# A scan layer's pieces for the next image, moved between a step's scan and its product with C

## The edit

In each step the pieces, and the addition of D*x for the first head (`skip_term(0)`), stand between the scan and the product with C. A piece that stood ahead of step i's first product now stands in step i - 1, so ahead of the product with C of that step. `skip_term(0)` stays in step 10.

```diff
                     if scan:
                         for i in range(STEPS):
                             h, s = divmod(i, S)
-                            run(prep, PREPARE_DVE.count(i))
-                            if i == S + 2:
-                                skip_term(0)
                             dve.wait_ge(sem("db_spread"), i + 1)
                             tt(dbx[:, i % 2, :], ps[:, 2 * HALF:4 * HALF], xp[:, mine, h, :],
                                ALU.mult).then_inc(sem("db_used"), 1)
@@
                             nc.vector.tensor_tensor_scan(states[:, i % 2, :], ps[:, 0:2 * HALF], dbx[:, i % 2, :], 0.0,
                                                          ALU.mult, ALU.add).then_inc(sem("da_used"), 1)
                             dve.wait_ge(sem("da_used"), i + 1)
+                            run(prep, PREPARE_DVE.count(i + 1))
+                            if i == S + 2:
+                                skip_term(0)
                             dve.wait_ge(sem("c_spread"), i + 1)
                             if i >= 2:
                                 dve.wait_ge(sem("summed"), i - 1)
```

## What the kernel has to compute

```python
def _selective_scan(x, dt, A, Bt, Ct, D):
    # x:(B,H,Dh,N) dt:(B,H,N) A:(H,S) Bt,Ct:(B,H,S,N) D:(H,) -> y:(B,H,Dh,N)
    dA = jnp.exp(dt[:, :, None, :] * A[None, :, :, None])
    dB = dt[:, :, None, :] * Bt
    def step(h, inp):
        dA_t, dB_t, x_t, C_t = inp
        h = dA_t[:, :, None, :] * h + dB_t[:, :, None, :] * x_t[..., None]
        return h, jnp.einsum('bhds,bhs->bhd', h, C_t)
    ...
    return jnp.moveaxis(ys, 0, -1) + D[None, :, None, None] * x

xz = silu(in_proj_w @ gn(x) + in_proj_b); x_ssm, res, gate = split(xz, 3)
xf = silu(depthwise_conv3(x_ssm) + dw_b)          # along the points
dt, Bt, Ct = parts of dbc_w @ xf + dbc_b          # dt through softplus
y = unpermute(_selective_scan(permute(xf), permute(dt), A, permute(Bt), permute(Ct), D))
x = x + silu(out_proj_w @ (y * silu(gate) + res) + out_proj_b)
```

## Baseline

| | |
|---|---|
| time, median of 3 runs | 5949.06 us (5909.21 to 5951.7) |
| span of the profiled execution | 5921.8 us |
| PE busy in the span | 5032.9 us (85%) |
| DVE busy in the span | 3610.3 us (61%) |
| ACT busy in the span | 1856.8 us (31%) |
| POOL busy in the span | 1464.4 us (25%) |

### Its profile

How to read it: one execution, slowest core, us unless ns; L and a number is a source line. 1 busy time by engine, 2 the same in 40 slices (tenths; PEclk the granted TensorE clock), 3 DMA queues, 4 the chain that set the end, 5 groups by cost and what they waited for, 6 DMA issues and landing times. The chain is left out here.

```text
span 5921.8 us, 79668 instructions
## 1 busy us (share of the span) xinstructions
PE 5032.9 (85%) x30592; PEld 2727.3 (46%) x30592; DVE 3610.3 (61%) x4317; ACT 1856.8 (31%) x2899; POOL 1464.4 (25%) x1828
## 2 busy tenths in 40 slices
PE   4877877876999799997998995999999967986987
PEld 2333333324777677766776772222222233232222
DVE  6888878885666566653222223767677765653764
ACT  2222222202222122210000003667677743641750
POOL 0222222230000000002001002555555543442540
PEclk7888888867999899998999997889799887777987
DMA  1000000001000000002211216889899968857962
GB/s 30 15 15 22 22 22 22 15 15 72 15 15 8 22 1 14 15 19 100 68 61 65 75 50 153 205 196 211 181 219 216 210 171 174 185 121 137 215 172 92
DMA packets 272018, 538.25 MB, mean 91 GB/s; under 512 B 167976, under 2 KB 169576, under 8 KB 264728
## 3 DMA queue, kind: packets, MB, share of 16 engines
q1 hardware_dynamic: 271640, 533.13, 36.3%
HBM read 419.75 MB, written 113.25 MB: 90 GB/s over the span
## 5 line engine op out<-in xcount | busy, mean ns | idle before, releaser
L1436 POOL TENSOR_SCALAR g_kw<-g_kw 128x512 f32<-128x512 f32 x1536 | 947.0, 641 | 904.3 <-ACT g_kw L1422 666.3
L1422 ACT ACTIVATE g_vw<-ps,l_index 128x512 f32<-128x512 f32 x1536 | 970.0, 685 | 409.5 <-PE ps L1478 409.4
L1455 DVE SCALAR_TENSOR_TENSOR g_prod<-g_vw,ps 128x1024 f32<-128x1024 f32 x768 | 902.7, 1217 | 271.4 <-PE ps L1493 270.8
L1296 PE MATMUL ps<-o_pad,o_ow 128*128 128x512 f32 x3456 | 851.8, 408 | 8.4 <-DVE o_pad L822 7.7
L1478 PE MATMUL ps<-g_coord,l_spread 80*128 80x512 f32 x1920 | 743.2, 489 | 125.2 <-DMA g_coord<-coords 125.1
L1093 PE MATMUL ps<-l_pair,l_w 128*128 128x512 f32 x3072 | 779.8, 403 | 0.0
L1478 PEld LDWEIGHTS ps<-g_coord,l_spread 80*128 80x128 f32 x1920 | 343.2, 213 | 906.3 <-ACT g_vw L1422 679.6
L1296 PEld LDWEIGHTS ps<-o_pad,o_ow 128*128 128x128 f32 x3456 | 656.8, 191 | 197.9 <-DVE o_pad L822 7.9
L1093 PEld LDWEIGHTS ps<-l_pair,l_w 128*128 128x128 f32 x3072 | 575.7, 191 | 156.4 <-issue 29.4
L1422 ACT ACTIVATE g_kw<-ps,l_index 128x512 f32<-128x512 f32 x384 | 264.3, 688 | 1176.3 <-PE ps L1478 1162.1
L1493 PE MATMUL ps<-g_kw,g_img 32*32 32x512 f32 x12288 | 508.9, 687 | 126.2 <-DVE g_prod L1455 100.0
(11 more groups left out here) (247 smaller groups left out, 4737.7 us busy)
## 6 DMA issues: line engine op xcount, KB each, us to landing
g_rows<-whole SPq DMA_DIRECT2D x1536, 192.0 KB, 4.9
coords<-o_parts SPq DMA_DIRECT2D x32, 1024.0 KB, 4.0
g_coord<-coords SPq DMA_DIRECT2D x96, 256.0 KB
l_x<-xcur SPq DMA_DIRECT2D x16, 1024.0 KB, 6.1
coords<-o_parts SPq DMA_DIRECT2D x32, 512.0 KB, 5.6
g_img<-dense SPq DMA_DIRECT2D x96, 128.0 KB, 4.4
gathered<-g_res SPq DMA_DIRECT2D x48, 256.0 KB, 4.7
l_xn<-in_x SPq DMA_DIRECT2D x8, 1024.0 KB, 5.0
```

The costliest lines, as they stand in the source:

```text
L1296: ins = nc.tensor.matmul(ps[:, lo:lo + HALF], ow[:, a, kk, tap, y, k * P:(k + 1) * P], padded_rows(pad[:, m, c, kk], j, tap), start=(n == ...
L1422: nc.scalar.activation(to, bank(a % RING), ACT.Relu, bias=index[:, 0:1]).then_inc(sem("ring_read"), 1)
L1436: nc.gpsimd.tensor_scalar(part, part, 1.0, 0.0, ALU.min, ALU.max).then_inc(sem("clamped"), 1)
L1455: nc.vector.scalar_tensor_tensor(prod[:, n % PB, 2 * half:2 * half + 2, :].rearrange("p r n -> p (r n)"), vw[:, n % VB, 2 * half:2 * half ...
```

## Expected

The prediction took DVE to bound the scan layer. It summed added stalls of 1.7 to 2.2 us in each of 7 blocks to 12 to 15 us and predicted 5958 us, range 5925 to 5985.

## Timing with the edit

New time over old: 0.9857, so faster.

| | before | after |
|---|---|---|
| time, median of 4 runs (the two kernels run in turn) | 5939.16 us (5909.21 to 5951.7) | 5842.62 us (5812.21 to 5865.23) |
| ratio, with its 95% interval | | 0.9857 (0.981 to 0.9904) |
| span of the profiled execution | 5921.8 us | 5843.8 us |
| DVE busy in the span | 3610.3 us | 3529.1 us |
| PE busy in the span | 5032.9 us | 5000.5 us |

What follows compares the result with a forecast made beforehand.

Steps and rivals of the forecast that it cites:

- DVE's own work per image therefore stays the same: In the scan layer, the change adds and removes no DVE operation, so DVE's work per image does not change.
- DVE bounds the scan: In the scan layer, three DVE operations back to back make up one step, 4.7 us in all.
- The stalls: At two pieces of each block: 0.5 us for the first turn piece, 1.2 to 1.7 us more for dt/B/C.
- The forecast's sum of 12 to 15 us: Added stalls of 1.7 to 2.2 us in each of 7 blocks, all on DVE's chain.
- PE gets its releases at the same points: In DVE's program, releases for first product and scan stay put; the release of C's bank comes after the piece.
- The gain had little room: DVE's waits for the first product, 57.3 us in 20 cases, are mostly the 9.4 us at a block's start, untouched.

## Afterwards

### Why the prediction was wrong

**The main cause.** The change made the pieces (the parts of DVE's preparation of the next image) shorter and not merely earlier: seven of the eight in a block (one call of `scan_block`) had an operation that was long, the piece that reads the dt/B/C projection in some blocks only. In the kernel before, POOL's addition of a step's result (2.35 us) was released by the product with C, right as DVE began a piece. DVE's second operation there stood still until the addition had ended: 3.25 us instead of 1.29 for the convolution's, 2.72 instead of 0.69 for the cast, 2.58 instead of 0.56 for a subtraction. With the pieces moved, the addition runs beside the next first product and scan, which read one operand from PSUM and keep their 1.22 and 2.29 us. DVE's busy time fell by 81.2 us, and the second layer starts 90.3 us earlier. Leaving DVE's order alone and only starting the additions later gave the same short operations: DVE was busy 701.7 us in six blocks, where the kernel before has 769.9 and the changed kernel 700.1. That alone gave 8.6 of the 12.6 us per block, about two thirds of the gain, and ratios of 0.9917 and 0.9881 to the kernel before. Putting the additions back on the moved pieces took the whole gain away (ratio 1.0054).

**The step that failed** is "DVE's own work per image therefore stays the same". It took the number of operations for the time that they take. The instructions are the same; their durations depend on what POOL does beside them, and DVE's busy time fell by 81.2 us. The trace of the kernel before had it: two operations of the same form in one piece, at 3254 and 1285 ns. The forecast put no gain into its sum, and never asked why one of the two was 2 us longer than its twin.

**What holds them up** needs no tile in common. An added POOL addition of constants into an idle tile made the scaling of a piece 1.99 us instead of 0.75 and raised DVE's busy time in six blocks by 38 us; memsets in its place, which read nothing, held up the scalings and the casts of 128x384, and left every operation with two inputs in SBUF at its time. The Trainium skill, page "SBUF — State Buffer", section "Who interferes with whom", says that DVE and GpSimd share a pair of SBUF ports under an exclusive lock, that an operation of DVE with two inputs in SBUF contends only with a GpSimd instruction that reads SBUF, and that casts, copies and scalings in a two-port mode contend with any. With that page the traces agree: the two-input subtraction of 1.22 us took 1.50 us in the mean with the spare addition and 1.225 with the memsets, the scaling of 0.75 us took 1.20 us with the memsets, and operations with one PSUM operand did not grow beside POOL's additions.

**That DVE bounds the scan** was right in the main: most of what DVE lost in busy time appeared in the length of a block. With only the two convolution pieces moved, DVE was busy 4.6 us less per block and the block was 3.9 us shorter. With the additions started later in the order of before, the two were 11.4 and 8.6 us, so PE's pace counts too.

**The stalls** were forecast at 0.5 us more for the first turn piece (it reads the transposed x of the first head) and 1.2 to 1.7 us more for the dt/B/C piece, in each block. In six blocks the first measured 3.9 us (0.65 per block) where there was none. The second measured 4.3 us in one trace of the changed kernel and 13.1 in another, against 7.6 before, so between 0.6 us less and 0.9 more per block. The first stall came at about the size argued; the second has no sure sign, and the forecast had it too large. What the forecast left out is PE's clock. The projection's last 16 matmuls took 3.47 us at a granted clock of 0.50 in four of the six blocks before, and all of the 7.6 us fell there; in the first trace of the changed kernel they took 1.87 to 2.00 us in all six. The eight transposes of the first turn took 1.91 us at 0.50 in the five blocks with a stall of 0.78 us, and 1.33 us in the one without, so part of that stall is the clock's. The forecast's sum of 12 to 15 us, added to the 5949 us that it started from, is 5961 to 5964 us and not the 5958 that it states; either is small beside the gain. Having PE's items ready earlier removed both stalls and gained nothing, as the waits for PE moved to other steps (blocks of 144.4 us against 142.7).

**"PE gets its releases at the same points"** held for the first product and the scan, but the release of C's bank did move behind the piece, and here the forecast had the sign wrong as far as the traces show. With no long operations in either order, the changed order has blocks shorter by 4.0 and 2.8 us in two pairs of traces. This is the rest of the 12.6 us per block. It goes by PE's pace: PE waits 11 to 13 us longer in six blocks of the changed order, in front of C's spread, but is busy 27 to 35 us less, at a granted clock of 0.91 and 0.89 in the mean against 0.87 in both traces of the other (two projection matmuls take 1.02 us at 2.4 GHz and 1.91 at 1.2). That the order causes the higher clock is not shown: it was seen in two pairs, two traces of the same changed kernel differ by 2.4 us per block, and with the additions put back on the pieces the changed order had a clock of 0.86 and blocks of 155.4 us. Why the clock was granted in one and not in the other stays open.

**The gain had little room**, the forecast said, because DVE waits little inside the scan. The reading was right: of the 57.3 us of waits for the first product, 50.3 us lie at the starts of eight blocks, 4.0 to 9.4 us each. But that bound counted idle time only. Time lost inside an operation shows as busy.

### What to carry to other kernels

Compare the duration of operations of one form: a mean 2 us above its twin, or a minimum far below the median, can be a wait hidden in busy time, and the timeline of GpSimd over the same microseconds shows whether it is the partner. In this kernel GpSimd's additions cost nothing beside operations of DVE that read one operand from PSUM and the other from SBUF; they were put there either by the order of DVE's program or by a wait that starts GpSimd later; the second took two lines and gave two thirds of the gain. A bound on a gain must include the lengthened operations and not only the idle time.

### What the runs showed of the hardware that was not expected

- POOL's addition and a DVE operation with two inputs in SBUF, or a cast, exclude each other for a whole instruction, either way round: POOL's addition took 2.35 us alone and 3.26 us when it came 0.16 us after the start of a DVE subtraction of two tiles in SBUF (1.22 us), while the next DVE cast took 2.72 us instead of 0.69. The kernel before, timelines of DVE and POOL:

```profile
509.61 1.22 DVE L545 TENSOR_TENSOR l_turned<-l_turned,l_ssm_xt 128x1024 f32<-128x1024 f32 x1
510.86 2.72 DVE L546 CAST l_ssm_xt<-l_turned 128x1024 bf16<-128x1024 f32 x1
```

```profile
509.77 3.26 POOL L428 TENSOR_TENSOR l_acc<-l_acc,l_seen 128x1024 f32<-128x1024 f32 x1 [7.20 <-DVE l_seen L619]
```

- The price does not depend on the size of what waits: an operation with two inputs of 128x16 took 2.09 us instead of 0.19 in one block of before.
- A copy by POOL of 1.04 us made a scaling of 128x16 take 1.01 us instead of 0.17, and memsets that read nothing made it 0.65 us.
